# A vision-transformer block on eight cores: all small steps placed anew, a first place for each pass, and another order in two groups of transfers

**Profile.** One profiled execution on the slowest core, in us unless ns is written; L12 is line 12 of the kernel. 1 busy time (PEld: TensorE's weight loads), 2 busy tenths in 40 slices (PEclk: granted clock), 3 DMA queues, 4 the chain that ended last, 5 costly groups with the idle time before them and its releaser, 6 DMA issues.

```text
span 630.0 us, 8721 instructions; the slowest of 8 cores (607.9 to 630.0 us)
## 1 busy us (share of the span) xinstructions
PE 499.2 (79%) x2952; PEld 416.9 (66%) x2952; DVE 355.4 (56%) x557; ACT 289.0 (46%) x415; POOL 270.8 (43%) x267
## 2 busy tenths in 40 slices
PE   6594824852658977988899797967998999899994
PEld 2262713431547865878677696866787889899994
DVE  3342427265485666862778958535888665475211
ACT  0322107575122748841334787521477884422341
POOL 3020799970012132475733343322334454456553
PEclk9787565675677779997799898997999999899998
DMA  7869578799313425288537463695447766579861
GB/s 198 222 177 120 152 243 271 244 241 229 49 51 101 134 70 168 69 116 192 194 115 220 112 218 109 149 181 137 135 131 195 228 185 183 168 218 266 247 200 27
DMA packets 64906, 104.98 MB, mean 167 GB/s; under 512 B 22240, under 2 KB 24928, under 8 KB 64864
## 3 DMA queue, kind: packets, MB, share of 16 engines
q1 hardware_dynamic: 56624, 77.99, 47.6%
q0 software_dynamic: 6656, 25.17, 12.8%
q10 hardware_dynamic: 1584, 1.29, 1.8%
HBM read 76.00 MB, written 18.48 MB: 150 GB/s over the span
## 4 chain that ended last, share of the span: by engine, by line
PE 54%; DVE 15%; DMA 9%; issue 9%; ACT 8%; SPq 4%; ACTq 1%; POOL 0%; POOLq 0%; DVEq 0%
PE ps L963 15%; PE ps L964 13%; PE ps L965 13%; PE ps L1035 4%; DVE probs L805 4%; PE ps L1069 3%; PE ps L988 3%; ACT probs L632 3%; DMA q_st<-lt_l 2%; DMA k_st<-ka_h 2%; DMA q_st<-qc_l 2%; DVE lows L783 2%; DMA x<-in_xT 2%; ACT probs L624 2%; SPq L429 1%
## 5 line engine op out<-in xcount | busy, mean ns | idle before, releaser
L527 POOL TENSOR_TENSOR hid_l<-hid,hid_h 128x396 fp32r<-128x396 f32 x128 | 138.4, 1084 | 274.9 <-DVE hid_h L885 217.1
L668 ACT ACTIVATE hid<-ps,b1s 128x396 f32<-128x396 f32 x128 | 75.0, 588 | 180.5 <-PE ps L965 180.0
L963 PE MATMUL ps<-xn_h,wf 128*128 128x396 f32 x256 | 97.6, 381 | 4.9 <-issue 4.9
L963 PE MATMUL ps<-hid_h,wf 128*128 128x396 f32 x256 | 96.4, 376 | 0.9 <-DVE yw L891 0.9
L964 PE MATMUL ps<-xn_l,wf 128*128 128x396 f32 x256 | 91.0, 355 | 0.0
L964 PE MATMUL ps<-hid_l,wf 128*128 128x396 f32 x256 | 90.6, 354 | 0.0
L965 PE MATMUL ps<-xn_h,wf 128*128 128x396 f32 x256 | 90.5, 353 | 0.0
L965 PE MATMUL ps<-hid_h,wf 128*128 128x396 f32 x256 | 90.4, 353 | 0.0
L805 DVE SCALAR_TENSOR_TENSOR probs<-probs,ps 99x792 f32<-99x792 f32 x64 | 60.4, 975 | 45.8 <-ACT probs L624 45.7
L783 DVE TENSOR_REDUCE lows<-ps 99x4 f32<-99x788 f32 x64 | 59.8, 971 | 36.2 <-PE ps L1035 35.9
L885 DVE CAST hid_h<-hid 128x396 fp32r<-128x396 f32 x96 | 38.8, 406 | 65.7 <-ACT hid L668 65.3
(11 more groups left out here) (103 smaller groups left out, 758.3 us busy)
## 6 DMA issues: line engine op xcount, KB each, us to landing
wf<-w_halves SPq DMA_DIRECT2D x232, 256.0 KB, 3.4
w_halves<-wf POOLq DMA_DIRECT2D x16, 1024.0 KB, 6.4
stage<-in_w POOLq DMA_DIRECT2D x16, 512.0 KB, 9.2
q_st<-qc_h SPq DMA_DIRECT2D x16, 198.0 KB, 7.9
x_odd<-in_xT SPq DMA_DIRECT2D x2, 1188.0 KB, 11.0
k_st<-ka_h SPq DMA_DIRECT2D x12, 198.0 KB, 10.6
out_rows<-rows SPq DMA_DIRECT2D x32, 52.0 KB, 2.2
q_st<-qc_l SPq DMA_DIRECT2D x8, 198.0 KB, 9.7
```

What stands on the lines that cost most here:

```text
L527: nc.gpsimd.tensor_tensor(hid_l[:, c % H_RING], hid[:, c % H_RING], hid_h[:, c % H_RING].bitcast(F32), ALU.subtract).then_inc(hidl_ready, 1)
L668: nc.scalar.activation(hid[:, c % H_RING], ps[:, U0 + c % 2, 0:N], ACT.Relu, bias=b1s[:, expert_of(c), c % FB:c % FB + 1]).then_inc(hid_re ...
L963: mm(place, wh, mh, start=start, stop=False)
```

**Old kernel.**

- Median of 3 runs: 626.72 us (624.0 to 631.88)
- The profiled execution's own time: 632.53 us
- Its span, slowest core (core 1): 630.0 us
- Spans of all cores: 607.9 to 630.0 us
- Mean granted TensorE clock, slowest core: 0.861
- Busy share PE / DVE / ACT / POOL: 79% / 56% / 46% / 43%
- First expert unit on TensorE: at 175.1 us

**Reference program.**

```python
h = patches @ W.T + b + pos            # class token put in front
x = layernorm(h)
q, k, v = split(x @ w_qkv.T)
attn = (q @ k.T) * hd ** -0.5
attn = attn - max(attn); s = where(attn >= 0, pos(attn), neg(attn)); attn = s / sum(s)
h = h + (attn @ v) @ w_out.T + b_o
x = layernorm(h)
y[e] = relu(x @ W1[e] + b1[e]) @ W2[e] + b2[e]          # for each expert e
u = sigmoid(x @ Wu + bu); k = clip(ceil(4 * u), 1, 4)
out = sum over i of where(k >= i, u / i, 0) * y[(position + i - 1) % 4]
h = h + out
```

**Modification.** Each pass has its own first place instead of one for all; between the passes' units there are now 5, 4 and 2 free places. All entries of the schedule are new. The number of places by which an engine's part follows a step is taken from a table, for the two layer norms apart. The high half of the carried rows is sent as soon as it is made, the low half afterwards. The stacking transfers go tile by tile and within a tile over the two partition halves, with k beginning at the upper half and q at the lower one. A branch that was never taken (`VECTOR_BLOCKS` was empty) is gone.

```diff
-        FFN_FROM, ALONE, FILL_RING = 78, 63, 75
+        FFN_FROM, ALONE, FILL_RING = (166, 235, 303, 369), 125, 160
...
+        AFTER = {"squares": (2, 2), "root": (2, 2), "xn high": (4, 4), "sum": (4, 4), "centre": (1, 1), "spread": (1, 1), "normal rows": (3, 3), "xn low": (5, 5), "gate product": 5,
+                 "poly": 1, "square": 0, "log": 2, "invert": 2, "whole": 2, "normal": 2, "att high": 4, "att low": 5, "lt low": 2, "sigmoid": 3}
...
-            {"embed": (3, 5), "mean": (8, 69), "var": (12, 73), "k": (22,), "q": (19,), "v": (38,), "stack k": (24,), "stack q": (36,),
-             "low": (37, 37, 37, 38, 39, 39, 39, 40, 41, 41, 44, 45, 48, 48, 48, 48), "lowT": (41, 49),
-             "gap": (43, 43, 43, 43, 44, 44, 44, 51, 54, 55, 55, 56, 57, 59, 59, 59), "weigh": (53, 55, 59, 62), "out": (67,), "z": (79,)},
-            {"embed": (16, 17), "mean": (20, 132), "var": (27, 136), "k": (42,), "q": (40,), "v": (78,), "stack k": (79,), "stack q": (68,),
-             "low": (80, 80, 81, 81, 82, 83, 83, 84, 93, 93, 94, 94, 95, 95, 100, 102), "lowT": (89, 103),
-             "gap": (91, 91, 92, 92, 98, 98, 102, 103, 106, 106, 110, 110, 113, 113, 115, 119), "weigh": (100, 107, 116, 122), "out": (128,),
-             "z": (153,)},
-            {"embed": (25, 28), "mean": (108, 196), "var": (112, 200), "k": (119,), "q": (121,), "v": (128,), "stack k": (121,),
-             "stack q": (122,), ... "out": (194,), "z": (215,)},
-            {"embed": (53, 54), "mean": (159, 260), "var": (176, 264), "k": (191,), "q": (185,), "v": (192,), "stack k": (194,),
-             "stack q": (190,), ... "out": (258,), "z": (277,)},
+            {"embed": (5, 5), "mean": (20, 152), "var": (24, 159), "k": (32,), "q": (29,), "v": (57,), "stack k": (34,), "stack q": (36,),
+             "low": (65, 65, 67, 67, 68, 68, 68, 68, 69, 69, 69, 71, 71, 75, 77, 80), "lowT": (69, 81),
+             "gap": (72, 72, 73, 76, 76, 77, 77, 83, 102, 103, 104, 105, 108, 108, 109, 131), "weigh": (83, 105, 131, 140), "out": (145,),
+             "z": (171,)},
+            {"embed": (28, 29), "mean": (32, 225), "var": (53, 230), "k": (98,), "q": (63,), "v": (141,), "stack k": (139,),
+             "stack q": (132,), "low": (147, 147, 153, 153, 155, 157, 170, 170, 174, 177, 180, 182, 184, 185, 186, 187), "lowT": (171, 189),
+             "gap": (175, 175, 178, 178, 183, 183, 192, 194, 196, 200, 202, 204, 205, 208, 208, 211), "weigh": (188, 200, 212, 217),
+             "out": (222,), "z": (236,)},
+            {"embed": (43, 59), "mean": (174, 289), "var": (186, 293), "k": (195,), "q": (215,), "v": (218,), "stack k": (211,),
+             "stack q": (216,), ... "out": (284,), "z": (307,)},
+            {"embed": (62, 91), "mean": (248, 355), "var": (255, 359), "k": (266,), "q": (274,), "v": (280,), "stack k": (275,),
+             "stack q": (275,), ... "out": (352,), "z": (378,)},
...
-            c, rest = divmod(g - FFN_FROM, 2)
-            return [c] if rest == 0 and is_unit(c) else []
+            return [t * UNITS + (g - first) // 2 for t, first in enumerate(FFN_FROM) if 0 <= g - first < PER_PAIR and (g - first) % 2 == 0]
...
-            for par in range(2):
-                for i, src in enumerate(tiles):
+            for i, src in enumerate(tiles):
+                for par in ((1, 0) if which else (0, 1)):
...
             def carry(f, img):
-
-                sp.wait_ge(ltl_ready, at(f, 2, img + 1))
                 part = slice(img * SP, (img + 1) * SP)
-                for par in range(2):
-                    for i, src in enumerate((lt_h, lt_l)):
+                for i, (src, ready) in enumerate(((lt_h, lth_ready), (lt_l, ltl_ready))):
+                    sp.wait_ge(ready, at(f, 2, img + 1))
+                    for par in range(2):
```

The steps' code then reads its delay from the table, for instance:

```diff
-                for p, ln in of_kind(g - 2, "var"):
-                    inverse_root(ln, p)
-                for p, ln in of_kind(g - 4, "var"):
-                    xn_high(ln, p)
+                for ln in range(2):
+                    for p, _ in of_kind(g - AFTER["root"][ln], "var", ln):
+                        inverse_root(ln, p)
+                    for p, _ in of_kind(g - AFTER["xn high"][ln], "var", ln):
+                        xn_high(ln, p)
```

More of the change, by code:

```diff
@@ L171, in vit_block @@
         square_ready = sem("square_ready")
-        quadratic_ready = sem("quadratic_ready")
         poly_ready = sem("poly_ready")
@@ L220, in vit_block @@
         PER_PAIR = 2 * UNITS
-        FFN_FROM, ALONE, FILL_RING = 78, 63, 75
+        FFN_FROM, ALONE, FILL_RING = (166, 235, 303, 369), 125, 160
         EARLY_PIECES, LATE_PIECES = (2, 3, 4, 5, 6, 7, 8, 9, 10, 11, 0, 1), (12, 13, 14, 15)
         IN_PLACE = (0, 1, 12, 13, 14, 15)
-        VECTOR_BLOCKS = ()
+        AFTER = {"squares": (2, 2), "root": (2, 2), "xn high": (4, 4), "sum": (4, 4), "centre": (1, 1), "spread": (1, 1), "normal rows": (3, 3), "xn low": (5, 5), "gate product": 5,
+                 "poly": 1, "square": 0, "log": 2, "invert": 2, "whole": 2, "normal": 2, "att high": 4, "att low": 5, "lt low": 2, "sigmoid": 3}
         BEHIND_STACK, CUT_AHEAD = 0, (6, 1)
@@ L236, in vit_block @@
-            {"embed": (25, 28), "mean": (108, 196), "var": (112, 200), "k": (119,), "q": (121,), "v": (128,), "stack k": (121,),
-             "stack q": (122,), "low": (129, 131, 133, 133, 135, 136, 138, 139, 145, 145, 147, 148, 149, 150, 152, 152), "lowT": (141, 158),
-             "gap": (154, 155, 155, 156, 156, 161, 161, 163, 165, 169, 169, 177, 179, 179, 180, 183), "weigh": (164, 175, 184, 189),
-             "out": (194,), "z": (215,)},
-            {"embed": (53, 54), "mean": (159, 260), "var": (176, 264), "k": (191,), "q": (185,), "v": (192,), "stack k": (194,),
-             "stack q": (190,), "low": (195, 195, 198, 198, 199, 200, 201, 201, 206, 206, 209, 209, 210, 210, 211, 214), "lowT": (202, 215),
-             "gap": (212, 212, 217, 217, 220, 220, 224, 227, 229, 229, 236, 237, 239, 241, 243, 244), "weigh": (226, 233, 245, 250),
-             "out": (258,), "z": (277,)},
+            {"embed": (5, 5), "mean": (20, 152), "var": (24, 159), "k": (32,), "q": (29,), "v": (57,), "stack k": (34,), "stack q": (36,),
+             "low": (65, 65, 67, 67, 68, 68, 68, 68, 69, 69, 69, 71, 71, 75, 77, 80), "lowT": (69, 81),
+             "gap": (72, 72, 73, 76, 76, 77, 77, 83, 102, 103, 104, 105, 108, 108, 109, 131), "weigh": (83, 105, 131, 140), "out": (145,),
+             "z": (171,)},
@@ new lines, in vit_block @@
+            {"embed": (28, 29), "mean": (32, 225), "var": (53, 230), "k": (98,), "q": (63,), "v": (141,), "stack k": (139,),
[3 more added lines that the diff above has]
+            {"embed": (43, 59), "mean": (174, 289), "var": (186, 293), "k": (195,), "q": (215,), "v": (218,), "stack k": (211,),
+             "stack q": (216,), "low": (223, 224, 224, 226, 226, 227, 227, 228, 229, 231, 231, 234, 235, 238, 250, 250), "lowT": (232, 252),
+             "gap": (237, 238, 241, 242, 244, 247, 251, 253, 257, 260, 262, 268, 269, 270, 271, 274), "weigh": (248, 257, 277, 279),
+             "out": (284,), "z": (307,)},
@@ L244, in vit_block @@
+            {"embed": (62, 91), "mean": (248, 355), "var": (255, 359), "k": (266,), "q": (274,), "v": (280,), "stack k": (275,),
+             "stack q": (275,), "low": (284, 286, 286, 287, 287, 288, 288, 291, 291, 292, 293, 295, 297, 300, 300, 306), "lowT": (295, 308),
+             "gap": (305, 309, 311, 312, 314, 319, 324, 324, 326, 327, 330, 333, 334, 337, 339, 339), "weigh": (320, 328, 342, 345),
+             "out": (352,), "z": (378,)},
         )
@@ L247, in vit_block @@
         CUT_ATT = SCHEDULE[0]["mean"][0] + 1
-        END = FFN_FROM + PAIRS * PER_PAIR + 2 * LAG + 8
+        END = FFN_FROM[LAST] + PER_PAIR + 2 * LAG + 8
         steps_at = {}
@@ L369, in late_place @@
         def late_place(piece, second):
-            return FFN_FROM + 4 * piece - CUT_AHEAD[second]
+            return FFN_FROM[0] + 4 * piece - CUT_AHEAD[second]
         CUTS = [(piece, second) for piece in EARLY_PIECES for second in range(2)] + sorted(
@@ L683, in _ @@
                     halves(b, a)
-                for p, ln in of_kind(g - 2, "mean"):
-                    squares(ln, p)
-                for p, ln in of_kind(g - 2, "var"):
-                    inverse_root(ln, p)
-                for p, ln in of_kind(g - 4, "var"):
-                    xn_high(ln, p)
+                for ln in range(2):
+                    for p, _ in of_kind(g - AFTER["squares"][ln], "mean", ln):
+                        squares(ln, p)
+                    for p, _ in of_kind(g - AFTER["root"][ln], "var", ln):
+                        inverse_root(ln, p)
+                    for p, _ in of_kind(g - AFTER["xn high"][ln], "var", ln):
+                        xn_high(ln, p)
                 for f, m in of_kind(g - 1, "embed"):
@@ L704, in _ @@
                     lowT_high(f, img)
-                for b, a in of_kind(g - 4, "weigh"):
```

(33 more changed lines are left out.)

**Estimate beforehand.** TensorE was taken to bound the kernel: a chain of waits to 175 us, holes among expert matmuls to 520, then nearly dense work. Gains 2 + 1 + 4 + 7 = 14 us, so 626.7 - 14 = 613 us, range 596 to 629.

**Outcome.** Run time went down by 6.5%.

The changed kernel takes 587.34 us (median of 5 runs, 583.2 to 588.07), where 626.72 us was measured before: a ratio of 0.9354, 95% interval 0.9306 to 0.9402. (Ratios here compare undisturbed executions only, so they can differ slightly from the quotient of two medians.)

What follows compares the result with a forecast made beforehand.

Steps and rivals of the forecast that it cites:

- The transfers: In the head's chain: carried rows' high halves sent first save 2 us, opposite halves for the stack's wait 1 us more.
- The head: Ahead of the first expert unit: second pair's values and six score blocks fill holes, 4 us of their 7 gained.
- The middle: From 175 to 520 us, among the experts' matmuls: 7 us of TensorE's 46.3 us idle goes.
- The reason given for the middle: Free places 5, 4, 2 and output projections 13 to 19 places ahead get the second layer norm through when wanted.
- The last passes: After 520 us: work is nearly dense and the change leaves it so; no gain counted.
- The other side: Moved work lengthens the head's chain by 7 us, free places idle TensorE about 7 more: 640 us; slower given 0.08.

**Why the time fell by 39 us and not by 14.**

**Main cause.** The gain lies in the order of the small steps among the expert units, in the first two passes. With only the places behind the first expert unit new, the kernel took 592.19 us against 625.79, 33.6 of the 38 us that all places bring. On one core, core 0, this took 22.9 us of idle out of TensorE in those two passes (44.9 to 22.0 us), and 9.4 us of busy time, with the granted clock up from 0.86 to 0.93 in the first. On the mean of the eight cores, all places together took the first pass from 151.7 to 130.4 us and the second from 129.2 to 115.1. Not shown is which collision is worth how much: the waits that went are many and small. On core 0, before, these were 8.2 us for VectorE's polynomials, 4.8 for layer norm's sums of squares, 4.2 for the output projection's operand, 3.8 and 3.2 for landings and a hole of 6.9 us; after, about 1, 0, 1.7 and 0.4 us are left of them. Those for the minima stayed, 9.1 and 9.8 us. Nor does a run keep the order and take the free places between the passes out, so their share is open.

**The transfers, forecast as 3 us: wrong in the time.** I had priced the high halves of the carried rows sent first at 2 us and the opposite halves of the two stacks at 1 us, out of an issue of 1.43, a landing of 8.15 and a wait of 10.6 us. With both alone the kernel took 626.14 us against 625.79 (ratio 0.9988 to 1.0041), and without them, with all places new, 587.94 us against 587.34 for the whole change. The high halves did shorten their wait: it was 5.4 us on the mean of the eight cores, against 9.8 and 7.6 us in two executions with the old transfers. The first carried rows were read at 93.5 us before, 88.1 with the transfers alone, 88.3 with the places alone and 84.5 with both. But the kernel's time didn't follow; where the gain went is not shown. The places act on the same wait. Before, on the slowest core, the minima were transposed at 78.8 us, and VectorE made the next pair's low q and k halves at 79.0 and 83.7 us ahead of their low half, so that the issue began at 85.0 us; in the changed kernel the low q half is made ahead of the minima (63.7 us on its slowest core) and the low k half long after them (107.2 us).

**The head, forecast as 4 us by filling: right in size, in part by luck.** New places ahead of the first expert unit alone gave 4.7 us (621.05 against 625.79). I had the second pair's values and six score blocks, 7 us of TensorE, move ahead of that unit. The values had stood there before: their place was the unit's own, and at one place small steps go first. Only the score blocks moved; on core 0 the head does 25 more matmuls, in the same 166 us.

**The middle, forecast as 7 us: the step that failed.** It was the term that mattered, and mis-sized: 33.6 us measured. I had the idle of the middle stretch, 46.3 us, and took 7 us of it without going through its waits one by one. Two things are missing in the reckoning. First, most of the holes could go: three fifths of the idle did on core 0 and two thirds on the slowest cores (46.3 to 15.0 us). Second, idle is not the whole price of a hole: behind a wait of 6.94 us matmuls started 0.33 us apart for some 3 us instead of 0.18 us, about 1.8 us more by estimate (nine matmuls in 3.42 us), at a granted clock of 0.55 there and 1.00 behind it. A page of the Trainium skill, "TensorE: Matmul & The Clock Gate", section "What's actually happening", says that the array's clock has two levels, 1.2 GHz when it has been idle and 2.4 GHz; the trace agrees, with starts 0.33 and 0.18 us apart, nearly two to one.

**The reason given for the middle: little of the gain is seen in it.** I named the free places between the passes and the output projections placed well ahead, so that the second layer norm would be through in time. The wait for the sums of squares did go, but it was 4.8 us of 44.9. With the second pair's steps and the five free places behind the first pass new, and the later pairs' old, the kernel still took 624.15 us against 627.04. With all new but the fourth pair's, it took 628.84 us against 624.31, and with all new but the second pair's steps behind the first expert unit, 615.75 us. The loss stayed in the passes in which the old pair's steps stand, but there it was larger than with all pairs old: with the second pair old the first pass took 166.4 us on the mean of the eight cores, against 151.7 with all old and 130.4 with all new, while the second and third passes kept their gain. So pairs that share a pass have to be placed for each other.

**The last passes, forecast as unchanged: right.** On core 0 the third pass went from 93.7 to 92.6 us, and what follows it from 75.4 to 76.3 us.

**The other side, 640 us by a longer head and idle free places: did not happen.** The head was no longer on core 0, and with the free places the first two passes' idle fell to 18.3 us.

**What to carry to other kernels.**

Where one engine has work enough to fill the span, add up its idle in the stretch and ask how much of it the other engines' rates force to stay: if none of them is busy over 70%, as here, the answer may be little, and an order can recover most of it, along with the clock that holes cost. Steps over several engines that share a stretch are to be placed and tested together: with one or two pairs' steps put back to an old order it was worth 3 or 9 us of 38 or lost 4.5 us, and one step moved by hand to end the longest wait cost 8.6 us. And a shorter wait is no gain until the time shows it: another order of the transfers took 2 to 4 us off the wait that it was meant for, and the kernel's time stayed.

**What was not expected of the hardware.**

- Moving one group of transfers ahead in a queue did not bring the reader of both groups forward. With the fourth pair's k made and sent earlier, both groups of six still share SyncE's issues, which take 0.6 us each by the rows, and the second group's last issue came at 406.0 us (407.3 us in the kernel before). The kernel took 635.66 us against 627.04.
- With the fourth pair's steps at their old places and the others' new, VectorE's order made a 5.4 us hole on TensorE: 2.66 us of reciprocals and 1.04 us of transposes of other pairs stood ahead of a 0.97 us minimum. The Trainium skill's "PSUM — Partial Sum Buffer", section "Engine vs sequencer instructions", has "ScalarE/VectorE/GpSimdE queues are strict FIFO"; the rows agree, the cast and the minimum starting only at 437.89 and 438.13 us.
- A lower granted clock cost little where holes were left: in the changed kernel's first pass the slowest core ran at 0.83 and took 132.5 us, core 0 ran at 0.93 and took 130.9 us. The 7.3 us more of busy time went mostly into idle that was there (13.2 us against 7.4). Core 2 is like the slowest (0.83, 131.2 us, 7.3 us of idle), and the other five took 128.8 to 130.9 us at 0.93 to 0.96. These are cores of one execution, and no run isolates it.
